# An attention block in fp32r: the moving operand of every large matmul is read from its last column to its first

### What does this kernel compute?

```python
xn = group_norm(x, gn_gamma, gn_beta)
q = conv1x1(xn, wq, bq).reshape(B, C, H * W)
k = conv1x1(xn, wk, bk).reshape(B, C, H * W)
v = conv1x1(xn, wv, bv).reshape(B, C, H * W)
energy = jnp.einsum('bci,bcj->bij', q, k) * C ** (-0.5)
attn = jax.nn.softmax(energy, axis=-1)
out = jnp.einsum('bij,bcj->bci', attn, v).reshape(B, C, H, W)
out = conv1x1(out, wp, bp)
return out + x
```

### What was edited?

A helper builds the same rows of an array with a step of -1 that start at the last column. The moving operand and the PSUM output of each of the 9216 matmuls get it, so that column n of the moving operand still lands in column n of the bank. The stationary operands, the order of the matmuls, the gaps between the arrays, and the small matmuls stay as they were, and so do the 64 that form g and m at the start.

```diff
+        def from_the_end(ap):
+
+            return bass.AP(ap.tensor, ap.offset + ap.shape[1] - 1, [list(ap.ap[0]), [-1, ap.shape[1]]])
+
...
-                    nc.tensor.matmul(acc, left_hi(k), right_hi(k), start=(k == 0), stop=False)
-                    nc.tensor.matmul(acc, left_hi(k), right_lo(k), start=False, stop=False)
-                    last = nc.tensor.matmul(acc, left_lo(k), right_hi(k), start=False, stop=(k == n - 1))
+                    nc.tensor.matmul(from_the_end(acc), left_hi(k), from_the_end(right_hi(k)),
+                                     start=(k == 0), stop=False)
+                    nc.tensor.matmul(from_the_end(acc), left_hi(k), from_the_end(right_lo(k)),
+                                     start=False, stop=False)
+                    last = nc.tensor.matmul(from_the_end(acc), left_lo(k), from_the_end(right_hi(k)),
+                                            start=False, stop=(k == n - 1))
...
-                            last = nc.tensor.matmul(ps_e[:, t % 2, pix], left[:, k, tile], right[:, k, pix],
-                                                    start=start, stop=stop)
+                            last = nc.tensor.matmul(from_the_end(ps_e[:, t % 2, pix]), left[:, k, tile],
+                                                    from_the_end(right[:, k, pix]), start=start, stop=stop)
```

### What does the profiler show before the change?

One profiled execution on the slowest core, in us unless ns is written; L12 is line 12 of the kernel. 1 busy time (PEld: TensorE's weight loads), 2 busy tenths in 40 slices (PEclk: granted clock), 3 DMA queues, 4 the chain that ended last, 5 costly groups with the idle time before them and its releaser, 6 DMA issues.

```text
span 2190.1 us, 25779 instructions
## 1 busy us (share of the span) xinstructions
PE 2184.0 (100%) x9386; PEld 1755.5 (80%) x9386; DVE 1257.4 (57%) x1992; ACT 521.7 (24%) x713; POOL 33.0 (2%) x82
## 2 busy tenths in 40 slices
PE   9999999999999999999999999999999999999999
PEld 5888888888888888888888888888888888888887
DVE  8664665646656466564656646466464665646443
ACT  2322222222222222221222222222222222212221
POOL 1000000000000000000000000000000000000000
PEclk9999999999999999999999999999999999999999
DMA  3343342423324244242432424334233342423314
GB/s 144 97 130 101 97 130 83 135 97 120 126 75 133 96 129 132 69 132 89 135 116 83 128 88 134 106 92 130 86 127 105 92 135 82 135 96 114 109 57 134
DMA packets 140717, 240.87 MB, mean 110 GB/s; under 512 B 15664, under 2 KB 81200, under 8 KB 140592
## 3 DMA queue, kind: packets, MB, share of 16 engines
q1 hardware_dynamic: 139200, 236.00, 33.7%
q10 hardware_dynamic: 1392, 3.15, 0.4%
HBM read 138.42 MB, written 100.66 MB: 109 GB/s over the span
## 4 chain that ended last, share of the span: by engine, by line
PE 99%; DMA 0%; DVE 0%; SPq 0%; issue 0%; DVEq 0%
PE ps_e L454 33%; PE ps_a L395 22%; PE ps_a L396 22%; PE ps_a L397 22%; PE ps_a L523 1%; DMA x<-x 0%; DVE bn L663 0%; PE ps_e L433 0%; SPq L317 0%; PE ps_a L438 0%; DVE g_lo L895 0%; DVE res L799 0%; DVE t_bias L750 0%; DVE mv L672 0%; SPq L315 0%
## 5 line engine op out<-in xcount | busy, mean ns | idle before, releaser
L395 PE MATMUL ps_a<-pt_hi,v_hi 128*128 128x512 f32 x992 | 393.6, 397 | 0.0
L396 PE MATMUL ps_a<-pt_lo,v_hi 128*128 128x512 f32 x992 | 393.6, 397 | 0.0
L397 PE MATMUL ps_a<-pt_hi,v_lo 128*128 128x512 f32 x992 | 390.1, 393 | 0.0
L454 PE MATMUL ps_e<-xn_hi,u_hi 128*128 128x512 f32 x1024 | 322.5, 396 | 0.8 <-DVE t_bias L750 0.8
L454 PE MATMUL ps_e<-xn_hi,u_lo 128*128 128x512 f32 x1024 | 321.5, 395 | 0.0
L454 PE MATMUL ps_e<-xn_lo,u_hi 128*128 128x512 f32 x1024 | 321.1, 395 | 0.0
L575 ACT ACTIVATE pt_hi<-blocks_in 128x1024 fp32r<-128x1024 f32 x124 | 131.1, 1057 | 651.0 <-PE ps_a L397 434.0
L768 DVE TENSOR_REDUCE row_max<-ps_e 128x1 f32<-128x1024 f32 x128 | 156.6, 1224 | 220.3 <-PE ps_e L454 220.1
L799 DVE SCALAR_TENSOR_TENSOR res<-ps_a,o_bias,res 128x512 f32<-128x512 f32 x128 | 95.7, 748 | 259.2 <-PE ps_a L397 249.8
L570 ACT ACTIVATE prob<-ps_e,neg_shift 128x1024 f32<-128x1024 f32 x128 | 142.3, 1112 | 396.1 <-DVE neg_shift L770 395.9
L454 PEld LDWEIGHTS ps_e<-xn_hi,u_lo 128*128 128x128 f32 x1024 | 192.5, 188 | 46.1
(11 more groups left out here) (99 smaller groups left out, 2173.6 us busy)
## 6 DMA issues: line engine op xcount, KB each, us to landing
scratch<-blocks_out SPq DMA_DIRECT2D x512, 128.0 KB, 2.3
blocks_in<-scratch SPq DMA_DIRECT2D x128, 512.0 KB, 3.3
res<-x SPq DMA_DIRECT2D x128, 256.0 KB, 3.1
out<-res SPq DMA_DIRECT2D x128, 256.0 KB, 2.0
x_in<-x SPq DMA_DIRECT2D x60, 512.0 KB, 5.3
w_k<-wk ACTq DMA_DIRECT2D x4, 256.0 KB, 4.9
w_q<-wq SPq DMA_DIRECT2D x4, 256.0 KB, 6.1
x<-x ACTq DMA_DIRECT2D x2, 512.0 KB, 9.3
```

The lines of the kernel that those rows point to most:

```text
L395: nc.tensor.matmul(acc, left_hi(k), right_hi(k), start=(k == 0), stop=False)
L396: nc.tensor.matmul(acc, left_hi(k), right_lo(k), start=False, stop=False)
L397: last = nc.tensor.matmul(acc, left_lo(k), right_hi(k), start=False, stop=(k == n - 1))
L454: last = nc.tensor.matmul(ps_e[:, t % 2, pix], left[:, k, tile], right[:, k, pix], start=start, stop=stop)
```

### How long did it take before?

| | |
|---|---|
| time, median of 3 runs | 2191.27 us (2191.07 to 2192.24) |
| the profiled execution's time | 2191.87 us |
| its span | 2190.1 us |
| TensorE matmul busy | 2184.0 us (100%), 9386 instructions |
| TensorE weight load busy | 1755.5 us (80%) |
| VectorE busy | 1257.4 us (57%) |
| ScalarE busy | 521.7 us (24%) |
| mean granted clock of TensorE | 1.000 |

### Did it help?

New time over old: 1.0069, so slower.

| | before | after |
|---|---|---|
| time, median of 3 runs | 2191.27 us | 2206.56 us (2206.44 to 2206.62) |
| span of the profiled execution | 2190.1 us | 2204.7 us |
| TensorE matmul busy | 2184.0 us | 2198.9 us |
| TensorE weight load busy | 1755.5 us | 1757.9 us |
| mean granted clock of TensorE | 1.000 | 1.000 |

The changed kernel is slower: 15.3 us, a ratio of 1.0069 with a 95% interval of 1.0046 to 1.0091.

What follows compares the result with a forecast made beforehand. TensorE was taken to bound the kernel from end to end: 9216 large matmuls near 231 ns make about 2130 of 2190 us. The change adds 9216 times 0 ns, giving 2192 us, range 2140 to 2265 us.

Steps and rivals of the forecast that it cites:

- likeliest case: All 9216 large matmuls: nothing moves, 9216 times 0 ns, 2192 us; within 0.2% had a chance of 0.37.
- TensorE bounds the kernel, and the change adds no wait: Whole kernel: large matmuls wait 0.0 to 0.8 us in a group, the 188 ns weight load hides under the matmul before.
- Each ns more in a start costs 9.2 us: Distance between starts of the 9216 large matmuls: each ns more costs 9.2 us, so 4 ns make 2229 us.
- All stages show about 231 ns although their arrays and gaps differ: Matmul starts in all stages: about 231 ns despite different arrays and gaps, so neither addresses nor direction matter; 0 ns change.
- The gaps may suit an upward stream: Moving reads: gaps might suit streams that run upward, making downward slower at 9.2 us per ns; slower had chance 0.35.
- The way to slower: Matmul starts: gaps suited to upward streams or slower downward bank writes, 9.2 us per ns; slower had chance 0.35.
- A bank may be written more slowly downward: PSUM writes of the matmuls: downward might be slower, 9.2 us per ns in a start; slower had chance 0.35.
- The faster side: Weight load and moving stream meeting in SBUF: half of 18 ns per matmul gone, about 2108 us; faster had chance 0.28.

### Why was the prediction wrong in its likeliest case?

**The cause.** The change turns the order of the moving operand's 16-byte blocks (four columns each) around, and behind a stream that reads them from the last to the first, the next matmul started no sooner than 230 ns later in any of these runs. With the read alone turned around the kernel took 2207.01 us, with the write alone 2191.87 us, against 2191.27 us for the kernel before and 2206.56 us for the whole change. Without the gaps (the eight small unused arrays between the operand arrays), where the distances of nearly all matmuls are alike, an upward stream costs 226.7 ns and a downward one 233.3 ns; in whole kernels without gaps that is 2144.91 us upward and 2201.90 us downward. Blocks of four columns in downward order with the columns inside upward took 2201.65 us, also without gaps, and the reverse 2145.38 us. The change cost only 15.3 us because the gaps had already taken 46.7 us of the 57.0 us from the upward kernel: with them its starts lie 232.3 ns apart on average, from 225 to 239, and turning the read around took the average to 233.9 and every distance to 230 ns or more.

- *TensorE bounds the kernel, and the change adds no wait.* Right. Its large matmuls wait 0.0 to 0.8 us in a group before and after, and the weight load takes 188 ns in both.
- *Each ns more in a start costs 9.2 us.* Right: starts went from 232.3 to 233.9 ns, 14.7 us of the 15.3 us.
- *All stages show about 231 ns although their arrays and gaps differ, so the cost doesn't hang on addresses, hence not on direction.* This step failed, and with it the likeliest case of 2192 us. It went by one stage (231.2 ns) and the mean over an image (233.4 ns). The means of the products, 231.1 to 233.3 ns, hid single distances of 225 to 239 ns that come again in a fixed order. Taking the gaps out, and nothing else, took the upward kernel to 2144.91 us. Means that lie close together were taken for a cost that addresses don't touch; they were mixtures. That the time came out only 15.3 us from 2192 us was luck with these gaps: without them the same turn of the read costs 57.0 us.
- *The gaps may suit an upward stream.* The way to slower was named, but its reason was the reverse: the gaps cost the upward stream 46.7 us, and the downward one 4.7 us (2206.56 against 2201.90 us).
- *A bank may be written more slowly downward.* Not so: 2191.87 us with the write alone turned around. The Trainium skill, on its page "SBUF — State Buffer" (section "Door 1: The DMA port swizzle"), says that PSUM has lines of 8 bytes and that any access to it which isn't contiguous slows matmuls; a step of -1 on the write side shows nothing of that here, at a ratio of 1.000 (0.999 to 1.001).
- *The faster side: a start is some 18 ns longer than 512 columns would take at one column a cycle (213 ns), and half of that goes if a downward stream runs alongside the weight load without meeting it.* No downward stream gained so: none came under 230 ns. With most weight loads cut from 128 to 32 columns (188 to 108 ns) the downward kernel still took 2203.69 us, 19.5 us more than the upward one with the same cut, so the cost is not in proportion to the load.

The time of 2206.56 us lies in the range of 2140 to 2265 us, and slower had a chance of 0.35, nearly that of no change.

The same section of the Trainium skill's page "SBUF — State Buffer" says that SBUF has lines of 16 bytes, that accesses within one line run at full rate, and that each step to a new line is penalised. That the order within 16 bytes costs nothing (2145.38 against 2144.91 us) agrees with it. By it alone the two directions would cost the same, as both step to a new line every four columns; they differ by 57.0 us, and the measurement decides.

What stays open: why blocks in downward order are slower, and which two reads it is whose addresses matter to an upward stream. The runs show that it is the order of the blocks and the shift of the arrays against each other; they don't show the part of the memory that does it. The weight loads were read in the same direction in every run, so it isn't shown whether a downward read is slow by itself or only against such a load. What runs beside the moving read does take part in an upward stream's distances: with most loads cut to 32 columns their mean rose from 231.2 to 232.5 ns in the product of the input with g and from 231.1 to 232.2 ns in that with m, and fell from 232.4 to 230.1 ns in the scores and from 233.3 to 231.9 ns in the product with the softmax. Such matmuls also write fewer rows of a bank, so this doesn't settle that it is the load. The shorter loads were tried with the gaps only, and the gaps were taken out all at once, so which of them cost the 46.7 us isn't known.

### What carries over to other kernels?

Where matmuls run back to back, read the single distances between starts, not their mean: in this kernel distances of 225 to 239 ns that came again in a fixed order went with where the arrays lay, and 2.1% of the time lay in them. Read a moving operand upward, as far as this fp32r kernel shows it; the order of the columns within 16 bytes and the order of the writes to the bank were free here (2145.38 against 2144.91 us and 2191.87 against 2192.14 us). Unused space between operand arrays is to be tried against none at all: here the kernel was fastest, at 2144.91 us, with the arrays packed so that both operands of a product start at the same place within 128 bytes.

### What did the runs show of the hardware?

- A steady fp32r matmul of 512 columns with a 128-column weight load under each starts the next one after 226.7 ns with an upward read and 233.3 ns with a downward read (a V stage without gaps), at the full granted clock of 2.4 GHz. One column a cycle would make 213.3 ns, an estimate from that clock, which no steady stretch here came to. The Trainium skill's page "TensorE: Matmul & The Clock Gate" (section "Wait — 56ns, not 53.3ns?") gives 215.7 ns for 512 columns back to back once the clock is full; no stage of these kernels, which load new weights for every matmul, came to that, and the measurement decides.
- An upward stream is open to where the arrays lie (227.2 ns on average packed, 232.3 ns with the gaps, there from 225 to 239), a downward one hardly (233.4 and 233.9 ns on average). One packed and one gapped arrangement were measured.
- The weight load of 32 columns took 108 ns, that of 128 columns 188 ns: 96 columns less saved 80 ns, 0.83 ns each. By that 32 columns make some 27 ns, an estimate, and some 81 ns of a load's length don't go with its columns. With 496 of 576 loads cut so, the upward kernel gained 7.9 us of 2192.14 us.
